# A sandwich of windowed attention and a recurrent-routed mixture of experts: the bias load one block later, the counting products behind step 11, and the whole first part mixed and normed beside the last 18 pair tiles

### What does this kernel compute?

```python
x = x + layernorm(attention(layernorm(x)))   # 16 heads, 13 neighbours of each token, bias rpb, softmax, projection
y = layernorm(x)                             # input of the second half
# routing: a GRU over the 512 tokens, hidden size 8*128, all 8 sequences side by side
r = sigmoid(xr + hr); z = sigmoid(xz + hz); n = tanh(xn + r * hnn); h = (1 - z) * n + z * h
# 8 routing vectors of 128 per token; a gram matrix of them gives one penalty over all tokens;
# scores = cosine distance of (y @ expr_w.T) and the routing vectors * (1 + penalty)
top_v, top_i = top_k(scores, 2); mult = softmax(top_v)
out = sum over the two chosen experts of mult * (silu(y @ gate.T) * (y @ up.T) @ down.T)
x = x + layernorm(out + shared_expert(y))
```

### What does the change do?

1. The 16 loads of the bias leave block 1 and stand at the head of SP's list in block 2.
2. `count_pairs(pe, n - 2)` moves within step 11 from ahead of the state products to behind them.
3. In the last block, from pass 60 on, all 24 tiles of the first part are mixed (24 in 18 passes, in the pattern 1, 1, 2), loads from DRAM run ahead of it, and the first 12 are normed on ACT (two per pass, 70 to 75) and added on POOL (two behind each of the sends 71 to 76). The copy of turned rows for tiles 60 to 77 goes from DVE to ACT (`late_turned`). SP stores tiles 0 to 5 before the last 8 loads, and the other 26 behind them. The groups that share a scale are (0,12), (12,24), (24,28), (28,32).

```diff
-                for t in range(TPS):
-                    lo, hi = (NS if t == 0 else 0), (P - NS if t == TPS - 1 else P)
-                    sp.dma_start(bias_win[lo:hi, t, :, :],
-                                 bass.AP(tensor=rpb.tensor, offset=NS, ap=[[0, hi - lo], [2 * K - 1, HEADS], [1, K]])
-                                 ).then_inc(bias_in, 16)
-                for n in range(NS):
-                    for row, t, col in ((n, 0, 2 * NS - n), (P - NS + n, TPS - 1, NS - 1 - n)):
-                        sp.dma_start(bias_win[row:row + 1, t, :, :], rpb[:, col:col + K].unsqueeze(0)).then_inc(bias_in, 16)
                 sp.wait_ge(in_ready, 16 * (3 + B))
...
             @block.sync
             def _(sp):
 
+                for t in range(TPS):
...
                 for g in range(3):
                     sp.dma_start(raw[1][:, g * G:(g + 1) * G].rearrange("p (m k) -> p m k", k=C),
...
                         token_n()
                         token_share(k + 1, 1)
-                        if k == 11 and n >= 2:
-                            pe.wait_ge(wrap_read, n + 2)
-                            count_pairs(pe, n - 2)
...
                     state_share(k, 1, range(EARLY, CH)).then_inc(gates_ps[1], 1)
+                    if k == 11 and n >= 2:
+                        pe.wait_ge(wrap_read, n + 2)
+                        count_pairs(pe, n - 2)
...
-        GROUPS = [(0, 8), (8, 16), (16, 24), (24, 28), (28, 32)]
+        GROUPS = [(0, 12), (12, FIRST), (FIRST, 28), (28, 32)]
         BACK_AT = SLOTS[0] - 1 + NX
-        MIX_AT = SLOTS[0] + 6
-        EARLY_MIX = S - MIX_AT
-        ROOT_AT = MIX_AT + GROUPS[0][1] + 2
+        MIX_AT = SLOTS[0] + 5
+
+        def mixed_by(i):
+
+            return 0 if i < MIX_AT else FIRST * (i + 1 - MIX_AT) // (S - MIX_AT)
+
+        def loaded_by(i):
+
+            return 0 if i < BACK_AT else min(FIRST, 4 * (i + 1 - BACK_AT) // 3)
+
+        ROOT_AT = next(i for i in range(S) if mixed_by(i) >= GROUPS[0][1]) + 1
+        APPLY_AT = ROOT_AT + 1
+
+        def applied_by(i):
+
+            return 0 if i < APPLY_AT else min(GROUPS[0][1], 2 * (i + 1 - APPLY_AT))
...
                 for i in range(S):
                     load_pairs(i)
-                    if i >= BACK_AT:
-                        load_back(i - BACK_AT)
-                for m in range(S - BACK_AT, NT):
+                    for m in range(loaded_by(i - 1), loaded_by(i)):
+                        load_back(m)
+                for m in range(loaded_by(S - 1), FIRST):
                     load_back(m)
-                    if m >= FIRST:
-                        store(m - FIRST)
-                for m in range(NT - FIRST, NT):
+                for m in range(6):
+                    store(m)
+                for m in range(FIRST, NT):
+                    load_back(m)
+                for m in range(6, NT):
                     store(m)
...
+                def late_turned(i):
+                    act.wait_ge(hidT_ps, i + 1)
+                    act.wait_ge(pair_ps, i - 1)
+                    nc.scalar.copy(hidT[:, i % 2, :], psum[:, 4 + i % 2, 0:FC * P]).then_inc(hidT_late, 1)
...
                     if i == 20:
                         gap_exps()
+                    if i > MIX_AT:
+                        late_turned(i - 1)
                     if i == ROOT_AT:
                         roots(0)
-                    if ROOT_AT + 2 <= i < ROOT_AT + 2 + GROUPS[0][1]:
-                        apply(i - ROOT_AT - 2)
+                    for m in range(applied_by(i - 1), applied_by(i)):
+                        apply(m)
...
                 for i in range(S):
                     send(i)
-                for m in range(NT):
+                    for m in range(applied_by(i - 2), applied_by(i - 1)):
+                        residual(m)
+                for m in range(applied_by(S - 2), NT):
                     residual(m)
...
                     pairs_hidden(i)
-                    if i >= 1:
+                    if 1 <= i <= MIX_AT:
                         hidden_turned(i - 1)
...
-                    if MIX_AT <= i:
-                        mix(i - MIX_AT)
                     if i == ROOT_AT + 1:
                         scales(0)
-                hidden_turned(S - 1)
-                for g in range(1, len(GROUPS)):
-                    for m in range(max(EARLY_MIX, GROUPS[g][0]), GROUPS[g][1]):
+                    for m in range(mixed_by(i - 1), mixed_by(i)):
+                        mix(m)
+                scales(1)
+                for g in range(2, len(GROUPS)):
+                    for m in range(*GROUPS[g]):
                         mix(m)
                     scales(g)
```

More of the change, by code:

```diff
@@ L346, in _ @@
             def _(sp):
+                for t in range(TPS):
+                    lo, hi = (NS if t == 0 else 0), (P - NS if t == TPS - 1 else P)
+                    sp.dma_start(bias_win[lo:hi, t, :, :],
+                                 bass.AP(tensor=rpb.tensor, offset=NS, ap=[[0, hi - lo], [2 * K - 1, HEADS], [1, K]])
+                                 ).then_inc(bias_in, 16)
+                for n in range(NS):
+                    for row, t, col in ((n, 0, 2 * NS - n), (P - NS + n, TPS - 1, NS - 1 - n)):
+                        sp.dma_start(bias_win[row:row + 1, t, :, :], rpb[:, col:col + K].unsqueeze(0)).then_inc(bias_in, 16)
                 for g in range(3):
@@ L1534, in sandwich @@
         f_root, f_scale, f_shift = (old_routes[:, i * NT:(i + 1) * NT] for i in range(2, 5))
-        GROUPS = [(0, 8), (8, 16), (16, 24), (24, 28), (28, 32)]
+        GROUPS = [(0, 12), (12, FIRST), (FIRST, 28), (28, 32)]
         BACK_AT = SLOTS[0] - 1 + NX
-        MIX_AT = SLOTS[0] + 6
-        EARLY_MIX = S - MIX_AT
-        ROOT_AT = MIX_AT + GROUPS[0][1] + 2
+        MIX_AT = SLOTS[0] + 5
[7 more added lines that the diff above has]
+            return 0 if i < APPLY_AT else min(GROUPS[0][1], 2 * (i + 1 - APPLY_AT))
+        assert applied_by(S - 1) == GROUPS[0][1]
+        hidT_late = sem("hidT_late")
         def turned_bank(o):
@@ L1649, in turn_hidden @@
                     pe.wait_ge(pair_hid_done, i + 1)
-                    if i >= 2:
+                    if 2 <= i < MIX_AT + 2:
                         pe.wait_ge(hidT_done, i - 1)
+                    if i >= MIX_AT + 2:
+                        pe.wait_ge(hidT_late, i - 1 - MIX_AT)
                     for f in range(FC):
@@ L1656, in pair_down @@
                 def pair_down(i):
-                    pe.wait_ge(hidT_done, i + 1)
+                    if i < MIX_AT:
+                        pe.wait_ge(hidT_done, i + 1)
+                    else:
+                        pe.wait_ge(hidT_late, i + 1 - MIX_AT)
                     if i >= 2:
@@ L1802, in _ @@
                         gap_exps()
+                    if i > MIX_AT:
+                        late_turned(i - 1)
                     if i == ROOT_AT:
                         roots(0)
-                    if ROOT_AT + 2 <= i < ROOT_AT + 2 + GROUPS[0][1]:
-                        apply(i - ROOT_AT - 2)
+                    for m in range(applied_by(i - 1), applied_by(i)):
+                        apply(m)
                 pairs_out(S - 2)
+                late_turned(S - 1)
                 pairs_out(S - 1)
-                for m in range(max(0, S - ROOT_AT - 2), GROUPS[0][1]):
-                    apply(m)
                 for g in range(1, len(GROUPS)):
```

### What does the profiler show before the change?

The page is one execution under the profiler, slowest core; times in us unless marked ns, Lnnn a source line. Parts: engine busy times, 40 slices in busy tenths (PEclk is TensorE's granted clock), DMA queues, the critical chain, the costliest instruction groups (busy, mean ns, idle before and its releaser), DMA issues. The chain is left out here.

```text
span 4179.6 us, 180937 instructions
## 1 busy us (share of the span) xinstructions
PE 3793.9 (91%) x76068; PEld 2618.1 (63%) x76068; DVE 2983.3 (71%) x14310; ACT 1775.9 (42%) x6271; POOL 329.1 (8%) x621
## 2 busy tenths in 40 slices
PE   4999557999999999999999999999999999999885
PEld 3777444666666666666666666666666666666553
DVE  2677655777777777777777777777777777777645
ACT  1111323444444444444444444444444444444434
POOL 1211000000000000000000000000000000000034
PEclk9889878999999999999999999999999999999998
DMA  2011479000000000000000000000000000000223
GB/s 68 21 40 43 162 125 62 3 6 6 6 6 6 6 6 6 6 6 6 6 6 6 6 6 6 6 6 6 6 6 6 6 6 6 6 6 5 62 56 97
DMA packets 153886, 94.68 MB, mean 23 GB/s; under 512 B 51749, under 2 KB 144677, under 8 KB 153093
## 3 DMA queue, kind: packets, MB, share of 16 engines
q1 hardware_dynamic: 148548, 73.97, 9.0%
q0 software_dynamic: 4544, 9.35, 0.7%
HBM read 49.82 MB, written 33.46 MB: 20 GB/s over the span
## 5 line engine op out<-in xcount | busy, mean ns | idle before, releaser
L1149 PE MATMUL psum<-room,h_parts 128*32 128x384 f16 x65536 | 2854.6, 329 | 76.5 <-DVE h_parts L1278 38.9
L1149 PEld LDWEIGHTS psum<-room,h_parts 128*32 128x32 f16 x65536 | 1870.9, 97 | 966.3 <-DVE h_parts L1278 269.9
L1240 DVE STREAM_TRANSPOSE turned<-psum 128x128 f32<-128x128 f32 x1024 | 311.6, 304 | 670.1 <-PE psum L1149 669.9
L1342 ACT ACTIVATE r_by<-gates 128x32 f32<-128x32 f32 x1024 | 255.0, 249 | 1020.1 <-DVE gates L1219 1020.1
L1266 DVE TENSOR_TENSOR_SCAN state<-w_by,h_terms 128x128 f32<-128x128 f32 x1024 | 435.2, 425 | 141.5 <-ACT h_terms L1348 2.3
L1351 ACT ACTIVATE h_parts<-state 128x32 f16<-128x32 f32 x1024 | 282.8, 276 | 503.3 <-DVE state L1266 503.3
L841 DVE CUSTOM_DVE_ANT_0 products<-routes 128x128 f32<-128x128 f32 x1855 | 479.9, 271 | 3.7 <-PEq L1090 1.9
L1258 DVE TENSOR_TENSOR_SCAN pre_n<-r_by,n_terms 128x96 f32<-128x96 f32 x1024 | 366.6, 358 | 24.2 <-ACT r_by L1342 4.1
L1219 DVE TENSOR_TENSOR gates<-turned 128x32 f32<-128x32 f32 x2048 | 365.7, 179 | 0.0
L1250 DVE STREAM_TRANSPOSE n_terms<-psum 128x128 f32<-128x128 f32 x1024 | 333.5, 326 | 0.0
L1348 ACT ACTIVATE h_terms<-pre_n 128x32 f32<-128x32 f32 x1024 | 270.0, 264 | 122.0 <-DVE pre_n L1258 5.2
(11 more groups left out here) (225 smaller groups left out, 2789.7 us busy)
## 6 DMA issues: line engine op xcount, KB each, us to landing
xs_room<-in_L_ffn_gru_w_hh_dram SPq DMA_DIRECT2D x16, 1536.0 KB, 6.9
pairs_scratch<-zero_row SPq DMA_DIRECT2D x1, 17280.0 KB, 111.9
room<-pairs_scratch SPq DMA_DIRECT2D x78, 64.5 KB, 1.8
bias_win<-xn_scratch SPq DMA_DIRECT2D x64, 64.0 KB, 2.4
room<-outs_scratch SPq DMA_DIRECT2D x32, 128.0 KB, 2.4
room<-in_L_attn_x_dram SPq DMA_DIRECT2D x8, 256.0 KB, 5.3
x_scratch<-room SPq DMA_DIRECT2D x8, 256.0 KB
xn_scratch<-room SPq DMA_DIRECT2D x8, 256.0 KB, 2.3
```

What stands on the lines that cost most here:

```text
L1149: last = nc.tensor.matmul(psum[32 * j:32 * j + 32, bank_of(k, half), 0:3 * P], h_parts[:, q, c, :], w_hh_s[:, s, half, 4 * c + j, :, :].re ...
L1240: nc.vector.transpose(turned[:, half, 0, :], gate_bank(k, half, 0)).then_inc(r_turned[half], 1)
```

### What were the times without the change?

| what | value |
|---|---|
| executions | 4159.22, 4165.3, 4178.99 us |
| profiled execution, its span | 4181.37 us, 4179.6 us |
| PE busy | 3793.9 us, 91% of the span |
| DVE, ACT, POOL busy | 2983.3, 1775.9, 329.1 us |
| DMA | 94.68 MB, mean 23 GB/s |
| mean granted TensorE clock | 0.965 of full |

### Did it help?

Run time went down by 2.6%.

Four executions of the changed kernel, the profiled one among them, took 4050.8, 4061.93, 4066.46 and 4077.51 us; the median is 4064.2. Beside them the kernel before took 4172.2 (4159.2 to 4180.4, four). The ratio is 0.9744, with a 95% interval of 0.9700 to 0.9788: about 108 us faster. The forecast was 4044, with 4026 to 4064. It had the direction, and the sizes of parts A and B; its level was 20 us too low, and the time lies 0.2 us above the upper end of the range.

What follows compares the result with a forecast made beforehand. PE was taken to bound the recurrence, four fifths of the span, and SP's stores the end. Gains of 26 + 91 + 4 = 121 us off the median 4165.3 gave 4044 us, range 4026 to 4064.

Steps and rivals of the forecast that it cites:

- Part A: Program start: with the bias loads moved, block 2 begins at 18.0 instead of 44.04 us; gain 26 us, bounds 20 to 26.
- Part B: Recurrence, step 11: PE no longer waits for the picks before the counting products; gain 91 us, bounds 71 to 97.
- Part C: Pair loop and end of the last block: gain 4 us, bounds from 10 gained to 7 lost.
- the rival of 4050 us: Start of block 2: the bias comes up to 6 us late, giving 4050 us; chance 0.08.
- The rival in which they stay (4064 us): Recurrence: the half-speed stretches stay, so the count's move gains some 71 us, giving 4064 us; chance 0.07.
- the rival in which unbroken work makes the clock fall: Recurrence: without pauses, half-clock stretches appear, each losing PE about 19 us; ten make it 4234 us; chance 0.02.
- POOL's pause: Last block, between sends 71 and 72: POOL idles 7.16 us ahead of its first addition; send 77 comes 6.0 us later.
- POOL is not late: Last block: the 7.16 us pause ends with the sends, send 77 stays at 4144.0, giving 4038 us; chance 0.12.
- SP's last 26 stores to within 2 us of the end: Kernel end: SP's last 26 stores run in one piece to within 2 us of the end.
- the additions hold DVE up: Pair loop: 12 POOL additions of 0.44 us block DVE for 5.3 us, giving 4049 us; chance 0.03.
- the sum: Whole kernel: gains of 26 + 91 + 4 = 121 us; against the profiled execution of 4181.4 us, 4060.
- the attention's clock falls otherwise: Attention, begun 26 us earlier: one long half-clock stretch more or fewer is 16 us, giving 4028 or 4060; chance 0.20.

Runs made afterwards that it cites:

- e1: The kernel before with only the bias loads moved to the head of block 2; median 4154.5 us, ratio 0.9957 to the kernel before.
- e2: The kernel before with only the counting products moved behind the state products of step 11; median 4092.4 us, ratio 0.9801.
- e6: The changed kernel with the counting products in step 11 behind the first 48 of the 128 state products; 4069.1 us, ratio 0.9744.
- e9: The changed kernel with POOL configured for additions once in the recurrence, and the penalty's sum over rows made by a PE product; 4046.1 us, ratio 0.9718.
- e4: The changed kernel once more, unaltered, measured beside the kernel before; median 4058.3 us, ratio 0.9724.
- e5: The changed kernel with a one-column POOL addition behind send 30, so its configuration comes early; 4057.4 us, ratio 0.9717.
- e10: As e9, with ACT also issuing 12 of the 32 stores (tiles 6 to 17); 4044.9 us, ratio 0.9693.
- e7: The changed kernel with four copies on ACT at the end of block 1, to begin the attention later; 4051.9 us, ratio 0.9704.
- e8: The changed kernel with eight copies on ACT at the end of block 1, to begin the attention later; 4049.0 us, ratio 0.9691.
- e12: As e9, with one group of eight attention score products moved from the loop's place 1 to place 0; 4027.8 us, ratio 0.9652.

### Why was the prediction right, and where it failed?

**Part A, 26 us: right.** Block 2 began at 17.5 (forecast 18.0), the gain at L422 is 26.5, and the bias was not late, so the rival of 4050 us falls. SP's last bias load was issued by 46.44 us, 6.5 us ahead of L422. In `e1` the ratio shows 18 us (7 to 28) of the 26; whether the attention gave some back by its clock comes up again below.

**Part B, 91 us: right, 92.1 measured.** The tiles came 99.30 us apart, forecast some 99.3, and the half-speed stretches went with the pause. The rival in which they stay (4064 us) falls with `e2`, and so does the rival in which unbroken work makes the clock fall: it is 1.00 for 2920 us. `e6` adds that a pause of 0.4 us costs little more than its length.

**Part C, 4 us: POOL's pause right, the gain not shown, the end wrong.** POOL paused for 6.8 us at the forecast place, so the rival "POOL is not late" falls. Of the gain nothing can be told, 2.2 us in one pair of profiles, less than this block scatters. Two terms were off. Sends 60 to 71 took 27.4 us instead of 25.8, a cost that I had counted as nothing; that the crowding of ACT and DVE makes it is argued. And what ends the kernel is not SP. The forecast "SP's last 26 stores to within 2 us of the end" was missed narrowly: SP is done at 4056.4, 3.5 us before it.

That the additions hold DVE up had 0.03, and the earlier trace rows were too kind a choice. Before, the first half of one mix took nearly double beside POOL's additions, and so it was in `e9`, where the additions of the loop come beside mixes (in the changed kernel POOL's pause moved eight of the twelve behind the loop's last mix, which ended at 4025):

```profile
4157.34 0.62 DVE L1871 SCALAR_TENSOR_TENSOR room<-room 128x128 f32<-128x128 f32 x1
```

```profile
4003.98 0.75 DVE L1905 SCALAR_TENSOR_TENSOR room<-room 128x128 f32<-128x128 f32 x1
```

Alone such an instruction takes 0.32 to 0.35 us. So single ones are held up, these two by 0.3 and 0.4 us; all 16 instructions of the mixes that met an addition in `e9` took together about 1.3 us more than alone, not the 5.3 of the rival.

**The step that failed** is the one from the sum to the time: "The change should leave the number of these stretches as it is, on the median, so I take the 121 off the median: 4165.3 - 121 = 4044 us". Against its own profiled execution the sum gave 4060, and the changed kernel's profiled execution took 4061.9. Taking the 121 off a median of three put the forecast 16 us lower. The runs show in its place: that median lay 4 us under that of 60 executions (4168.9); and the median gain of the whole is 109 us (4168.9 against 4060.2), 12 less than the sum. The sum itself holds where the number of long stretches is the same. Both profiled executions had two, by luck, so the 119.7 between them is a difference at one state of the clock. Tile 1 comes at 720.95 us before with two stretches and at 707.75 with one (`e2`, which starts as before); with the early start it comes at 695.6, 699.6, 691.2 and 689.5 with two (the changed kernel, `e4`, `e1`, `e6`) and at 679.2, 682.1 and 682.1 with one (`e5`, `e9`, `e10`): on the mean 27 us earlier in either case.

The medians also hold how often the stretches come, which the 26 us earlier start may change, as the rival "the attention's clock falls otherwise" had it (4060 with one stretch more: the nearest of my cases, with 0.20). For it speaks the clock: the 12 executions of `e1` have a mean of 0.9646, 23 of the kernel before beside them 0.9673, and over those 23 each 0.001 less went with 3.4 us more. That makes 9 us, about what `e1` lacks of its 26. Against it, `e2` lacks 8 us of its 91 as well, with the start of before. So that the 12 us were lost there is argued, not shown: `e7` and `e8`, begun 1.6 to 1.8 us later, were at 4052 and 4049. What is shown is the source of the scatter that hid it: with the row of 24 products split, the program runs within 5.8 us. A range of 38 us was too narrow for a kernel whose executions span 27 to 55 us.

### What carries over to other kernels?

Take a change's sum off the execution from which its terms were read, and ask what makes executions of one kernel differ before moving it to a median: here one row of small products in each attention sequence was worth more scatter than parts A and C together brought. For the end of a kernel read the chain of waits to its last line, not the engine that is still issuing. And an engine that must be reconfigured can be made to do so where it idles: in a loop with a few small buffers the same 7 us come back as a delay of the loop. Before a difference of 2 us in one block is called a gain, look how much that block differs between profiles in which it is the same.

### What did the runs show of the hardware?

- Half-clock stretches of 37.5 us with PE busy throughout, which begin behind 24 products of 16 columns in a row (19 of 84 such rows, 0.5 to 1.0 us after the row's end; 31 more had a fall of 3.4 us, begun within 0.4 us of it), and did not begin behind 16 of them in `e12`. The stretch makes PE lose some 16 us of a sequence (58.7 us against 42.9).
- In the recurrence before, all 30 pauses of PE were 2.7 us long. With 12 of them went half clock for 3.4 us, begun 2.1 us or more after the pause had. With pauses of 0.4 us, 30 as well, went none.
- POOL stood still for 6.72 to 7.52 us in 14 profiles ahead of its first addition after a cross-partition reduction, wherever that addition stood, and indirect stores before and after it paid nothing. Ahead of L857, an index pattern after such a reduction, it was 7.09 us in the changed kernel, and on the way back, ahead of the next reduction (L873), 5.78.
- At the end of the last block POOL's DRAIN took 7.34 to 7.35 us in all 14 profiles; at the end of the recurrence 6.96 to 6.99.
- A VectorE instruction with two inputs in SBUF that met an addition of POOL took up to 0.62 us before, 0.75 in `e9` and 0.92 in the changed kernel, where it takes 0.32 to 0.35 alone; most others that met one took less than 0.1 us longer.
